# Ternary weights formed on ScalarE alone, and weights and Toeplitz halves loaded in one transfer each

### What is the reference?

```python
def ternary_quant(w):
    s = jnp.mean(jnp.abs(w))
    q = jnp.clip(jnp.round(w / s), -1.0, 1.0) * s
    return w + jax.lax.stop_gradient(q - w)

x = _layernorm(x + attn(x, q1_w, k1_w, q2_w, k2_w, v_w, o_w, lambda_param))
x = _layernorm(x + xattn(x, k, bias, ctx, ctx, 8))   # 32 filters of length 512, causal convolution, gated by ctx
h1 = jnp.einsum('bsd,hd->bsh', x, w1q)               # hidden size 1365
h3 = jnp.einsum('bsd,hd->bsh', x, w3q)
x = _layernorm(x + jnp.einsum('bsh,dh->bsd', silu(h1) * h3, w2q))
```

### What was edited?

ScalarE multiplies a piece by the reciprocal of the mean magnitude and adds 1.5*2^23, which rounds it to a whole number in fp32; a second pass subtracts the same constant and takes the sign. VectorE has no part in it. The pieces of a chunk come in one transfer of 768 KB from an array laid out chunk by chunk, into three slots of a chunk each (before: four of a piece each); the chunks 1 and 2 are loaded as the stage begins. A filter's two Toeplitz halves lie side by side in device memory.

```diff
-PIECE_SLOTS = 4
+PIECE_SLOTS = 3
...
-                dst = d["toeplitz"][at:at + TOEP_FILTERS, half]
+                dst = d["toeplitz"][at:at + TOEP_FILTERS, :, half]
...
-                sp.dma_start(toep[:, h % TOEP_SLOTS], d["toeplitz"][h].rearrange("a p n -> p a n")).then_inc(toep_loaded[h % TOEP_SLOTS], 16)
+                sp.dma_start(toep[:, h % TOEP_SLOTS], d["toeplitz"][h]).then_inc(toep_loaded[h % TOEP_SLOTS], 16)
...
-            def load_piece(p):
-                wait(sp, ternary_done, p - PIECE_SLOTS + 1)
-                c, k = p // 3, p % 3
-                sp.dma_start(piece(p), d["wffn"][:, k, c * D:(c + 1) * D]).then_inc(piece_loaded[p % PIECE_SLOTS], 16)
+            def load_pieces(c):
+                wait(sp, ternary_done, 3 * (c - PIECE_SLOTS) + 3)
+                sp.dma_start(pieces(c), d["wpieces"][c]).then_inc(piece_loaded[c % PIECE_SLOTS], 16)
 
             sp.dma_start(skip[:], d["skip"]).then_inc(skip_loaded, 16)
             load_rows(0)
+            for c in range(1, PIECE_SLOTS):
+                load_pieces(c)
...
-                if PIECE_SLOTS <= n + PIECE_SLOTS - 1 < PIECES:
-                    load_piece(n + PIECE_SLOTS - 1)
+                if n % 3 == 1 and PIECE_SLOTS <= n // 3 + PIECE_SLOTS < HC:
+                    load_pieces(n // 3 + PIECE_SLOTS)
...
-            def below_limit(p):
-                k = p % 3
-                act.wait_ge(piece_loaded[p % PIECE_SLOTS], 16 * (p // PIECE_SLOTS + 1))
-                wait(act, below_done, p)
-                act.activation(sign[:], piece(p), ACT.Sign, bias=limit[:, 1, k:k + 1], scale=-1.0).then_inc(sign_done, 1)
-                act.wait_ge(sign_done, p + 1)
+            def round_of(p):
+
+                c, k = p // 3, p % 3
+                act.wait_ge(piece_loaded[c % PIECE_SLOTS], 16 * (c // PIECE_SLOTS + 1))
                 wait(act, ternary_done, p - 1)
-                act.activation(below[:, p % 2, :], sign[:], ACT.Relu).then_inc(below_done, 1)
+                act.activation(rounded[:, p % 2, :], pieces(c)[:, k * D:(k + 1) * D], ACT.Identity,
+                               bias=t["round_at"][:, 0:1], scale=inv_mean[:, k:k + 1]).then_inc(rounded_done, 1)
+
+            def ternary_of(p):
+
+                act.wait_ge(rounded_done, p + 1)
+                act.activation(ternary[:, p // 3, p % 3, :], rounded[:, p % 2, :], ACT.Sign, bias=t["round_at"][:, 1:2]).then_inc(ternary_done, 1)
...
                 if n < PIECES:
-                    below_limit(n)
+                    round_of(n)
+                if 0 <= n - TERNARY_LAG < PIECES:
+                    ternary_of(n - TERNARY_LAG)
...
-            def ternary_of(p):
-                c, k = p // 3, p % 3
-                dve.wait_ge(below_done, p + 1)
-                dve.scalar_tensor_tensor(out=ternary[:, c, k, :], in0=piece(p), scalar=limit[:, 0, k:k + 1],
-                                         in1=below[:, p % 2, :], op0=ALU.is_gt, op1=ALU.subtract).then_inc(ternary_done, 1)
```

More of the change, by code:

```diff
@@ L44 @@
 G_SCALE = 2.0 ** -24
+ROUND_AT = 1.5 * 2.0 ** 23
 CX, CQ1, CK1, CQ2, CK2, CV, CO, CK, CLAM = range(9)
@@ L333, in attention @@
         ctx_chain, ctx_scale_ready, ones_ready = sem("ctx_chain"), sem("ctx_scale_ready"), sem("ones_ready")
-        wsum_ready, wall_done, limit_chain, limit_ready = sem("wsum_ready"), sem("wall_done"), sem("limit_chain"), sem("limit_ready")
+        wsum_ready, wall_done, limit_chain = sem("wsum_ready"), sem("wall_done"), sem("limit_chain")
         drain_chain, spread_done = sem("drain_chain"), sem("spread_done")
@@ L378, in first_loads @@
                 for h in range(TOEP_SLOTS):
-                    sp.dma_start(t["toep"][:, h], d["toeplitz"][h].rearrange("a p n -> p a n")).then_inc(t["toep_loaded"][h], 16)
+                    sp.dma_start(t["toep"][:, h], d["toeplitz"][h]).then_inc(t["toep_loaded"][h], 16)
                 sp.wait_ge(stacked, B * NBLK * COPIES * 16)
@@ L386, in first_loads @@
                 sp.wait_ge(chunk_summed, B * 3)
-                for p in range(PIECE_SLOTS):
-                    sp.dma_start(t["piece"](p), d["wffn"][:, p % 3, p // 3 * D:p // 3 * D + D]).then_inc(t["piece_loaded"][p], 16)
+                sp.dma_start(t["first_pieces"], d["wpieces"][0]).then_inc(t["piece_loaded"][0], 16)
             def step(b, par, now, before):
@@ L773, in weight_limits @@
             def weight_limits():
-                mean, limit, scal = t["w_mean"], t["limit"], t["ffn_scal"]
+                mean, scal = t["w_mean"], t["ffn_scal"]
                 dve.wait_ge(wall_done, 1)
@@ L777, in weight_limits @@
                 ch.then(dve.tensor_scalar(mean[:], ps_p[:, 0, 0:3], float(np.float32(1.0 / (HID * D))), None, ALU.mult))
-                ch.then(dve.tensor_scalar(limit[:, 0, :], mean[:], 0.5, None, ALU.mult))
-                ch.then(dve.tensor_scalar(limit[:, 1, :], mean[:], -0.5, None, ALU.mult))
-                dve.nop().then_inc(limit_ready, 1)
+                ch.then(dve.reciprocal(t["inv_mean"][:], mean[:]))
+                for k, sign in enumerate((1.0, -1.0)):
+                    ch.then(dve.memset(t["round_at"][:, k:k + 1], sign * ROUND_AT))
                 ch.then(dve.tensor_scalar(scal[:, 0:1], mean[:, 0:1], 1.0 / Y2_SCALE, None, ALU.mult))
@@ L966, in convolution_feed_forward @@
         sem = lambda name: ctx.enter_context(nc.semaphore(name))
-        ident, ternary, limit, scal, toep, ctx_cols, piece = (
-            t[k] for k in ("ident", "ternary", "limit", "ffn_scal", "toep", "ctx_cols", "piece"))
+        ident, ternary, inv_mean, scal, toep, ctx_cols, first_pieces = (
+            t[k] for k in ("ident", "ternary", "inv_mean", "ffn_scal", "toep", "ctx_cols", "first_pieces"))
         gate_rows = [rows.rearrange("p (b n) -> p b n", n=D) for rows in t["gate_rows"]]
@@ L994, in convolution_feed_forward @@
         g_lo = sb("g_lo", [P, 4, S], F16)
-        sign = sb("sign", [P, D], F16)
-        below = sb("below", [P, 2, D], F16)
+        late_pieces = sb("late_pieces", [P, PIECE_SLOTS - 1, 3 * D], F32)
+        rounded = sb("rounded", [P, 2, D], F32)
+        pieces = lambda c: late_pieces[:, c % PIECE_SLOTS - 1, :] if c % PIECE_SLOTS else first_pieces
         ps_c = ctx.enter_context(nc.psum_tensor("ps_c", [P, 2, D], F32))
@@ L1005, in convolution_feed_forward @@
         const_chain = sem("const_chain")
-        sign_done, below_done, ternary_done = sem("sign_done"), sem("below_done"), sem("ternary_done")
+        rounded_done, ternary_done = sem("rounded_done"), sem("ternary_done")
         prod_ready, hi_ready, lo_ready, conv_done, gated_done, sums_done = (
@@ L1394, in step @@
                     y2_of(r)
-                if 0 <= n - TERNARY_LAG < PIECES:
-                    ternary_of(n - TERNARY_LAG)
                 if 2 <= period < TILES + 2 and u == RESID3_AT:
@@ L1436, in build @@
         keep(ctx, "w_mean", [P, 3])
-        keep(ctx, "limit", [P, 2, 3])
+        keep(ctx, "inv_mean", [P, 3])
+        keep(ctx, "round_at", [P, 2])
         keep(ctx, "y1T", [P, B, KC * S])
@@ L1451, in build @@
         t["ctx_cols"] = (cols[:, 0:D // 2], cols[:, D // 2:D])
-        pieces = t["w_chunk"][:].rearrange("p k n -> p (k n)")
-        t["piece"] = lambda p: pieces[:, p % PIECE_SLOTS * D:p % PIECE_SLOTS * D + D]
+        t["first_pieces"] = t["w_chunk"][:].rearrange("p k n -> p (k n)")[:, 0:3 * D]
         keep(ctx, "ctx_scal", [P, 1])
@@ L1495 @@
               "filt": filt, "wffn": np.stack([w1, w3, w2], axis=1)}
+    arrays["wpieces"] = arrays["wffn"].reshape(P, 3, HC, D).transpose(2, 0, 1, 3).reshape(HC, P, 3 * D)
     arrays = {k: np.ascontiguousarray(a) for k, a in arrays.items()}
@@ L1502 @@
     d["filt_halves"] = nc.dram_tensor("filt_halves_dram", (2, FILTERS, D + P), F16, kind="Internal").ap()
-    d["toeplitz"] = nc.dram_tensor("toeplitz", (FILTERS, 2, P, D), F16, kind="Internal").ap()
+    d["toeplitz"] = nc.dram_tensor("toeplitz", (FILTERS, P, 2, D), F16, kind="Internal").ap()
     build(nc, d)
```

### Where does the old version spend its time?

The page is one execution under the profiler, slowest core; times in us unless marked ns, Lnnn a source line. Parts: engine busy times, 40 slices in busy tenths (PEclk is TensorE's granted clock), DMA queues, the critical chain, the costliest instruction groups (busy, mean ns, idle before and its releaser), DMA issues.

```text
span 1124.8 us, 20491 instructions
## 1 busy us (share of the span) xinstructions
PE 946.1 (84%) x7237; PEld 654.2 (58%) x7237; DVE 840.6 (75%) x1598; ACT 595.5 (53%) x1677; POOL 376.4 (33%) x552
## 2 busy tenths in 40 slices
PE   0274789898989898986757779999999999999985
PEld 0263566676767676763423356666666666666653
DVE  7654999999998989897769877757666665747443
ACT  0333877878787878797735655233223232232221
POOL 0000001010110101010137754666747584756421
PEclk9987999999999999998679999999999999999998
DMA  9146533434343434446118865545445443554000
GB/s 370 67 116 210 148 109 101 136 105 130 101 115 116 130 116 122 116 128 159 38 52 225 211 166 148 123 124 123 106 123 139 106 119 98 123 136 114 13 20 20
DMA packets 83062, 138.37 MB, mean 123 GB/s; under 512 B 9776, under 2 KB 58992, under 8 KB 77584
## 3 DMA queue, kind: packets, MB, share of 16 engines
q1 hardware_dynamic: 82960, 137.06, 44.6%
HBM read 103.38 MB, written 16.86 MB: 107 GB/s over the span
## 4 chain that ended last, share of the span: by engine, by line
PE 40%; DVE 4%; DMA 2%; issue 2%; ACT 1%; POOL 1%; DVEq 0%; POOLq 0%; ACTq 0%
PE ps_c L1109 16%; PE ps_h L1152 13%; PE ps_y L1165 7%; PE ps_r L1123 2%; DMA w_chunk<-in_wffn 2%; PE ps_f L1131 1%; DVE w_qkv L1322 1%; DVE gated L1317 1%; PE ps_f L1138 1%; DVE prod L1307 1%; POOL newton L102 0%; ACT sign L1198 0%; POOL rstd L103 0%; POOL prod_lo L1252 0%; DVE stats L1335 0%
## 5 line engine op out<-in xcount | busy, mean ns | idle before, releaser
L648 ACT ACTIVATE probs<-ps_s,neg_bias 128x256 f32<-128x256 f32 x512 | 236.0, 474 | 92.6 <-DVE neg_bias L809 91.7
L1109 PE MATMUL ps_c<-w_qkv,prod_hi 128*128 128x512 f16 (+3 forms) x1024 | 215.9, 300 | 28.4 <-DVE gated L1317 21.9
L1252 POOL TENSOR_TENSOR prod_lo<-prod,prod_hi 128x1024 f16<-128x1024 f32 x64 | 143.0, 2240 | 149.4 <-ACT prod_hi L1192 125.4
L801 DVE TENSOR_REDUCE row_max<-ps_s 128x4 f32<-128x1024 f32 x128 | 156.0, 1219 | 41.4 <-PE ps_s L462 40.9
L473 PE MATMUL ps_p<-x_halves,w_qkv 128*128 128x256 f16 x1344 | 160.0, 277 | 25.4 <-DVE qk L821 25.3
L1152 PE MATMUL ps_h<-y_hi,w_qkv 128*128 128x256 f16 x704 | 160.0, 274 | 1.4 <-DVE y_lo L1349 1.4
L1152 PE MATMUL ps_h<-y_lo,w_qkv 128*128 128x256 f16 x704 | 159.9, 274 | 0.0
L473 PEld LDWEIGHTS ps_p<-x_halves,w_qkv 128*128 128x128 f16 x1344 | 132.2, 99 | 46.0 <-DVE qk L821 28.6
L1109 PEld LDWEIGHTS ps_c<-w_qkv,prod_hi 128*128 128x128 f16 x1024 | 98.6, 98 | 92.2 <-issue 21.6
L1109 PE MATMUL ps_c<-w_qkv,prod_lo 128*128 128x512 f16 (+3 forms) x512 | 147.2, 300 | 0.0
L739 POOL TENSOR_TENSOR o_lo<-o_whole,o_hi 128x256 f16<-128x256 f32 x30 | 20.3, 678 | 361.0 <-ACT o_hi L673 361.0
(11 more groups left out here) (192 smaller groups left out, 1665.5 us busy)
## 6 DMA issues: line engine op xcount, KB each, us to landing
stack<-qk SPq DMA_DIRECT2D x384, 64.0 KB, 2.1
x_halves<-in_ctx_gate SPq DMA_DIRECT2D x16, 1024.0 KB, 10.1
xT<-in_ctx_gate SPq DMA_DIRECT2D x16, 1024.0 KB, 6.9
w_chunk<-in_wffn SPq DMA_DIRECT2D x8, 1056.0 KB, 7.8
w_chunk<-in_wffn SPq DMA_DIRECT2D x33, 256.0 KB, 5.3
toeplitz<-filt_halves_dram SPq DMA_DIRECT2D x8, 1024.0 KB
w_qkv<-toeplitz SPq DMA_DIRECT2D x32, 256.0 KB, 3.8
x_stage<-in_xT SPq DMA_DIRECT2D x4, 1024.0 KB, 8.8
```

Of the source, the lines that this page charges most:

```text
L648: ins = act.activation(probs[:, slot % 4, w, s, :], ps_s[:, 2 * (slot % 2) + w, s, :], ACT.Exp, bias=neg_bias[:, slot % 2, w, s:s + 1], sc ...
L801: dve.tensor_reduce(row_max[:, hp], ps_s[:, 2 * hp:2 * hp + 2], AX, ALU.max).then_inc(max_done, 1)
L1109: ins = pe.matmul(ps_c[:, n % 2, mb * P:D], x[:, h % 2, cols].rearrange("p g i j -> p (g i j)"), toep[:, h % TOEP_SLOTS, half, 0:D - mb * ...
L1252: pool.tensor_tensor(prod_lo[:, h % 2, at], prod[:, h % 2, at], prod_hi[:, h % 2, at], ALU.subtract).then_inc(lo_ready, 1)
```

### How long did it take before?

| What | Value |
|---|---|
| time, median of 3 runs (lowest to highest) | 1125.68 us (1124.79 to 1128.11) |
| profiled execution: its time, its span | 1126.64 us, 1124.8 us |
| TensorE matmul busy | 946.1 us (84%) |
| VectorE busy | 840.6 us (75%) |
| ScalarE busy | 595.5 us (53%) |
| GpSimd busy | 376.4 us (33%) |
| DMA bytes moved, mean rate | 138.37 MB, 123 GB/s |
| pieces of weights loaded: w_chunk<-in_wffn x33, 256.0 KB | 5.3 us to landing (median) |
| Toeplitz pairs loaded: w_qkv<-toeplitz x32, 256.0 KB | 3.8 us to landing (median) |

### Did it help?

Run time went down by 0.8%.

The changed kernel takes 1117.85 us (median of four runs, 1113.99 to 1119.55) against 1126.09 us (four runs as well): ratio 0.992, 95% interval 0.9894 to 0.9946, so it is 8.2 us faster. The profiled execution of it spans 1117.8 us (before 1124.8 us).

What follows compares the result with a forecast made beforehand. In the convolution stage's first 33 units it took VectorE's gating, not TensorE, as the limit, with transfers limiting the gain. 1125.7 us less 21.9 us of waits plus 8 us returning as data waits gives 1112 us, range 1104 to 1122 us.

Steps and rivals of the forecast that it cites:

- VectorE sets the pace of the stage, and its relief lets TensorE go: First 33 convolution units: TensorE's matmuls wait 21.9 us for VectorE's gating; without 36.1 us of weight forming most can go.
- ScalarE pays 0.09 us more a piece on an engine with slack: ScalarE's two passes a piece become two reading fp32, estimated 719 ns each; about 3 us more over 33 units.
- More pieces in flight and early loads help the transfers: Convolution stage's loads: nine pieces in flight instead of four, the first nine loaded while queues are idle; no separate size.
- longer rows: Transfers of the convolution stage: rows three times as long, two for the Toeplitz halves, help; no separate size.
- 8 us come back as waits for data, and nothing else does: Convolution stage: a quicker stage must move the same bytes in less time, so 8 of 21.9 us return as data waits.
- The prediction's way to the slow side: Sync queue held at chunk loads issues gate rows late, ScalarE stalls on 768 KB loads; 1131 us; chance of slower 0.05.

### Why was the prediction right, and which term was too small?

The prediction was 1112 us, from 21.9 us of TensorE's waits for VectorE less 8 us that come back as waits for data. The kernel takes 1117.85 us, inside the stated range: 8.2 us came through, and 13.7 us of the 21.9 us did not.

**The main cause of the gain.** The change takes the forming of the ternary weights off VectorE and loads nine pieces ahead instead of four; it takes both. With ScalarE's two passes alone and the loads as before, the kernel took 1123.36 us, 3 us less than before (ratio 0.9976, 0.996 to 0.9992), with ScalarE waiting 16.8 us for pieces. With the new loads alone and VectorE still at the weights it took 1126.98 us (1.0001, 0.9985 to 1.0018). Together they take 1117.85 us (0.992, 0.9894 to 0.9946).

- *VectorE sets the pace of the stage, and its relief lets TensorE go*: right in direction, but not alone. TensorE's waits for VectorE's gating fell from 21.9 to 7.9 us, and from 600 to 700 us TensorE was busy 90.91 us instead of 80.12 us. With the relief alone these waits fell further, to 4.0 us, and the kernel won only 3 us: the chain that ended last in the kernel before already held 19.3 us of loads of pieces.
- *ScalarE pays 0.09 us more a piece on an engine with slack*: the size was too small. It pays 0.17 us (812 and 708 ns instead of 719 and 630 ns); no run showed that this costs time.
- *More pieces in flight and early loads help the transfers*: right together, not taken apart; and longer rows, named beside them, do not help. With the new slots but rows of 2 KB (weights) and 1 KB (Toeplitz) as before, the kernel took 1118.63 us at 229 GB/s, against 1117.85 us at 227 GB/s. The early start can be followed in the next windows.
- *8 us come back as waits for data, and nothing else does*: the term that was too small, 13.7 us instead of 8 us. The next rows take it apart.

The windows of the stretch from the first convolution to the skip product of unit 28, of the kernel before and then of the kernel after (busy us and count of TensorE matmul, weight load, VectorE, ScalarE, GpSimd; granted clock, DMA share, GB/s):

```profile
581.68:677.16 95.48, 73.28 (x503) 42.89 (x504) 81.22 (x92) 56.62 (x85) 64.96 (x53) 0.98 0.73 187
```

```profile
581.43:669.50 88.07, 76.83 (x503) 44.90 (x504) 53.07 (x65) 58.78 (x84) 58.19 (x53) 0.92 0.80 219
```

Three things stand against the 21.9 us here. 7.9 us are still waits for the gating; of these, 2.16 and 3.20 us end right behind loads of gate rows, the 1 MB a filter that VectorE's gating multiplies with:

```profile
608.82 1.01 PE L1111 MATMUL ps_c<-w_qkv,prod_hi 128*128 128x512 f16 x2 [2.16 <-DVE gated L1325]
...
632.71 1.01 PE L1111 MATMUL ps_c<-w_qkv,prod_hi 128*128 128x512 f16 x2 [3.20 <-DVE gated L1325]
```

Another 3.2 us are waits that TensorE did not have there before, 2.1 us for GpSimd's input to the skip product (the matmul of the convolution block's skip path) and 1.1 us for the layer norm. And TensorE needs 3.5 us more for the same 503 matmuls (76.83 instead of 73.28 us), at a mean granted clock of 0.92 instead of 0.98. Together they are 14.6 us, and 21.9 less 14.6 is 7.3 us, where the stretch became 7.4 us shorter. So the 8 us of waits are about what the trace shows (7.9 us, not all of it for data); GpSimd's path and the clock are what the sum put at nothing. This is read from one execution of each kernel.

What the transfers do is shown by two more windows, 575 to 590 us and 590 to 660 us, of the kernel before and then of the kernel after:

```profile
575.00:590.00 15.00, 7.81 (x43) 4.19 (x42) 10.44 (x12) 8.71 (x12) 8.35 (x4) 0.67 0.27 79
590.00:660.00 70.00, 50.19 (x347) 28.32 (x345) 60.57 (x63) 41.26 (x60) 49.46 (x39) 1.00 0.84 217
```

```profile
575.00:590.00 15.00, 8.55 (x50) 4.93 (x50) 9.44 (x11) 8.24 (x10) 8.61 (x4) 0.68 0.53 170
590.00:660.00 70.00, 58.86 (x382) 33.18 (x381) 41.85 (x48) 49.31 (x69) 45.41 (x41) 0.93 0.85 228
```

Before, VectorE was busy 60.57 of 70 us and the DMA engines 0.84: two loads nearly level. The prediction read that load from one slice, 640 to 650 us. With VectorE relieved, the DMA share (0.85) and the rate (228 GB/s) hardly move, while the transfers begin earlier: 15 us at 170 instead of 79 GB/s are 1.37 MB more, which by an estimate from these rows, 1.37 MB at 228 GB/s, is worth up to 6.0 us of the 7.4 us. That the early start is what made the gain is argued and not shown; with the new loads alone the transfers began early too, at 149 GB/s from 575 to 590 us, and nothing was won.

That it is the rate, and not the order or the moment of the issues, is what three kernels speak for that move all bytes otherwise. With the chunk loads issued by ScalarE, so that SyncE's queue is never held by them, the time was 1118.14 us and the gate rows of even filters landed after 17.5 us instead of 12.0 us. With a third buffer for the gate rows, issued a filter earlier, VectorE's waits for them vanished, 10.6 us of waits for the context columns, from which VectorE forms its products, came up, and the time was 1117.23 us. With GpSimd's work cut besides, it was 1117.26 us. From 600 to 650 us these moved 227, 237 and 233 GB/s. It is not the rate alone: in the kernel with the third buffer the chain that ended last shows no transfer, and GpSimd's split into fp16 parts has 15.3% of it from 575 to 690 us. The prediction's way to the slow side, a sync queue held until ScalarE is done, does occur, but the first of these kernels lifts it and gains nothing.

Where bytes go away, some time does. Without the gate rows of filters 2 to 8, 7 MB, the kernel took 1114.4 us, 3.5 us less; the times' intervals (0.9893 to 0.9926 against 0.9894 to 0.9946) leave the size of it open. The stretch was 82.6 us, against 84.5 to 88.1 us in the six kernels with the new slots and all loads. With GpSimd's two passes of the skip path cut from 512 columns to one as well, it took 1111.7 us, 0.9815 to 0.9895. The same cut with all gate rows loaded gave 1116.52 us, no difference from the changed kernel. So experiments name 6.2 us of the 13.7 us, the gate rows' transfers first and GpSimd behind them. Of the 7.5 us from 1111.7 us to the full 21.9 us, the trace of the kernel with both cuts, gate rows and GpSimd's columns, shows most: TensorE still waits 4.3 us for GpSimd's input to the skip product, 1.4 us for the gating and 0.8 us for the layer norm, and needs 73.66 instead of 73.28 us for the 503 matmuls.

The clock can be followed in the windows of the kernel after around the first wait for gate rows:

```profile
602.50:608.50 6.00, 4.16 (x32) 2.10 (x30) 3.37 (x3) 4.08 (x6) 3.68 (x3) 1.00 0.74 198
608.50:612.00 3.50, 3.18 (x13) 1.70 (x14) 3.46 (x5) 1.79 (x3) 1.26 (x2) 0.52 0.76 259
612.00:618.00 6.00, 6.00 (x40) 3.52 (x38) 3.47 (x5) 3.51 (x6) 5.46 (x8) 1.00 0.93 241
```

TensorE stood waiting for 2.16 us until 608.8 us, and behind the wait its granted clock was 0.52, close to its lower level of 1.2 GHz, before it rose again to the full level of 2.4 GHz. The three units there took 6.61 us; at the full level they take 3 x 1.63 = 4.89 us. The same 6.61 us stand behind the second wait, of 3.20 us, at a clock of 0.51 from 632.5 to 636 us. Over the whole span TensorE is busy 948.8 us instead of 946.1 us with the same 7237 matmuls. The Trainium skill, page "TensorE: Matmul & The Clock Gate", section "HAM oscillation — how this bites in real kernels", describes waits for transfers between bursts of matmuls that lower the clock. The trace agrees for these two waits, with 0.52 and 0.51 behind them. But the kernel before had 15 waits for the gating, and behind the longest its clock stayed at 1.00:

```profile
661.53 0.61 PE L1109 MATMUL ps_c<-w_qkv,prod_hi 128*128 128x512 f16 x2 [3.30 <-DVE gated L1317]
```

```profile
661.50:665.00 3.50, 3.47 (x24) 1.59 (x25) 3.10 (x5) 2.88 (x6) 1.24 (x1) 1.00 0.68 173
```

So which waits cost the clock is not shown here.

### What carries over to other kernels?

Before the price of a relieved engine is booked as a gain, the next limits are to be read over the same stage: here the DMA engines were 0.84 busy under a VectorE that was 0.87 busy (60.57 of 70 us), and the chain that ended last already held 19.3 us of loads. What keeps a sum of waits from becoming gain shows in the trace in three forms, to be counted apart: waits for the relieved engine that stay because it now waits itself (7.9 us remained, not all for this reason), new waits for what was hidden before (3.2 us), and a lower clock of the engine that waits (3.5 us). Of what was tried to relieve the transfers, the order of issue, the queue, a third buffer and longer rows did not change the time; only moving fewer bytes went along with less of it.

### What did the runs show of the hardware that was not expected?

- Issuing the chunk loads from a second engine went along with slower transfers on the other queue (gate rows of even filters 17.5 us at the median of three loads, at most 23.4 us, instead of 12.0 us) at the same total rate of 227 GB/s from 600 to 650 us. The Trainium skill, page "DMA: Bandwidth & Descriptors", section "Issuing engines are not separate DMA queues", says that issuing from several engines only saves issue time; the runs agree, 1118.14 us against 1117.85 us.
- Rows of 2 KB and 6 KB a partition for 768 KB loads left the rate of this mix of transfers the same, 229 and 227 GB/s.
- TensorE's clock fell to 0.52 behind a wait of 2.16 us in the kernel after and stayed at 1.00 behind one of 3.30 us in the kernel before.
- ScalarE's pass that writes fp32 from fp32 with a bias and a scale takes 812 ns for 128x512, the sign pass to fp16 708 ns. The trace before has 719 ns for a sign pass from fp32 to fp16.
